# A decoder layer on one core: where the normed result and the queries are transposed

### What is the reference?

```python
x = _layernorm(x + mamba(x))                     # first stage, 16 sequences x 56 tokens, width 512
def _L0_xattn_ref(query, key):                   # key: 16 x 1500 x 512
    a = jnp.einsum('bqd,bkd->bqk', query, key)
    e = jax.nn.softmax(a, axis=-1)
    return jnp.einsum('bqk,bkd->bqd', e, key)
x = _layernorm(x + _L0_xattn_ref(x, ctx_4096))   # the normed result "x2"
# feed forward: base matmul, router over 8 experts, top 2, LoRA of rank 16
x = _layernorm(x + _L0_ffn_ref(x, ...))
```

### What was edited?

The transposes of `x2` move from behind the scores to before block 12 of the 16. The transposes of the next pair's queries move from before the feed forward to behind the transposed probabilities. ScalarE makes all sixteen query copies behind its two copies of the probabilities, where eight stood before them.

```diff
@@ scalar
                 probs_exp(u)
                 if u >= 1:
                     router_exp(u - 1)
-                if u + 1 < PAIRS:
-                    queries(u + 1, (0, 1))
                 probs_evac(u, 1)
                 probs_evac(u, 2)
                 if u + 1 < PAIRS:
-                    queries(u + 1, (2, 3))
+                    queries(u + 1, range(4))
@@ tensor, score(u)
                     elif b == NB // 2:
                         pe.wait_ge(s["kT_set"], 12 * u + 12)
+                    if b == 12:
+                        turn_x2(u - 1)
                     last = score_block(b)
                     if b % 8 == 7:
                         last.then_inc(s["s_mm"], 1)
@@ tensor, the loop over pairs
                 else:
                     score(u)
                 if u >= 1:
-                    turn_x2(u - 1)
-                if u + 1 < PAIRS:
-                    turn_queries(u + 1)
-                if u >= 1:
                     feed_forward(u - 1)
                 for r in range(KR):
                     turn_probs(u, r)
+                if u + 1 < PAIRS:
+                    turn_queries(u + 1)
                 values(u, 0)
```

More of the change, by code:

```diff
@@ L1443, in score_first, with turn_x2 @@
                 last.then_inc(s["s_mm"], 1)
+            def turn_x2(u):
+                pe.wait_ge(s["x2_done"], u + 1)
+                if u == 0:
+                    pe.wait_ge(s["psum_added"], GROUPS * TT)
+                at_least(pe, s["hw_evac"], u)
+                for k in range(KT):
+                    last = tr(misc[:, k * P:(k + 1) * P], x2[:, u % 2, k * P:(k + 1) * P], ident[:])
+                last.then_inc(s["x2_tr"], 1)
             def score(u):
@@ L1457, in score @@
                         last.then_inc(s["s_mm"], 1)
[L1459 to L1466, removed]
             def feed_forward(u):
```

### What does the profiler show before the change?

One profiled execution on the slowest core, in us unless ns is written; L12 is line 12 of the kernel. 1 busy time (PEld: TensorE's weight loads), 2 busy tenths in 40 slices (PEclk: granted clock), 3 DMA queues, 4 the chain that ended last, 5 costly groups with the idle time before them and its releaser, 6 DMA issues.

```text
span 1463.9 us, 29663 instructions
## 1 busy us (share of the span) xinstructions
PE 1416.2 (97%) x12560; PEld 1162.6 (79%) x12560; DVE 988.4 (68%) x1312; ACT 758.2 (52%) x1008; POOL 494.5 (34%) x368
## 2 busy tenths in 40 slices
PE   6999999999999999999999999999999988999995
PEld 5888989898989898988898888888888854545442
DVE  5774768476847684768476747674766596888764
ACT  6784637463756374637463646364636345543340
POOL 5252435242524253415341534243424230111101
PEclk9999999999999999999999999999999999999998
DMA  5431213131312131213121312131212176566600
GB/s 166 130 94 46 85 51 102 44 95 41 99 57 86 41 101 55 86 41 99 59 81 41 100 60 86 47 101 58 74 52 69 73 290 241 195 262 260 185 32 13
DMA packets 53361, 142.57 MB, mean 97 GB/s; under 512 B 9793, under 2 KB 9921, under 8 KB 46967
## 3 DMA queue, kind: packets, MB, share of 16 engines
q1 hardware_dynamic: 51534, 137.01, 28.9%
q0 software_dynamic: 1696, 3.67, 0.8%
HBM read 136.53 MB, written 2.29 MB: 95 GB/s over the span
## 4 chain that ended last, share of the span: by engine, by line
PE 85%; DVE 6%; issue 3%; DMA 2%; ACT 2%; POOL 1%; DVEq 0%; POOLq 0%; ACTq 0%
PE bank L1200 47%; PE bank L1267 20%; PE bank L1244 4%; PE bank L1231 4%; PE bank L1506 3%; PE bank L1422 2%; DVE keysT L956 2%; DMA x1p<-acc 2%; PE bank L1477 2%; DVE conv L829 1%; PE bank L1492 1%; PE bank L1254 1%; PE bank L1473 1%; POOL x1p L487 0%; DVE h_lo L801 0%
## 5 line engine op out<-in xcount | busy, mean ns | idle before, releaser
L1200 PE MATMUL bank<-h_hi,w_hi 128*128 128x448 f32 x1152 | 338.4, 375 | 4.0 <-DVE conv L829 3.9
L434 POOL TENSOR_TENSOR y_lo<-yg,y_hi 128x896 fp32r<-128x896 f32 x63 | 134.2, 2130 | 586.3 <-ACT y_hi L607 551.9
L1200 PE MATMUL bank<-h_lo,w_hi 128*128 128x448 f32 x1152 | 327.8, 366 | 0.0
L1200 PE MATMUL bank<-h_hi,w_lo 128*128 128x448 f32 x1152 | 327.2, 365 | 0.0
L829 DVE SCALAR_TENSOR_TENSOR conv<-bank,conv_w,conv 128x880 f32<-128x880 f32 (+2 forms) x240 | 268.0, 1117 | 86.3 <-ACT conv L580 80.6
L1200 PEld LDWEIGHTS bank<-h_lo,w_hi 128*128 128x128 f32 x1152 | 216.9, 188 | 17.2
L1200 PEld LDWEIGHTS bank<-h_hi,w_lo 128*128 128x128 f32 x1152 | 216.7, 188 | 17.5
L1200 PEld LDWEIGHTS bank<-h_hi,w_hi 128*128 128x128 f32 x1152 | 208.3, 189 | 22.1 <-DVE conv L829 4.7
L876 DVE TENSOR_TENSOR hd_dt<-bank,dt_j 128x512 f32<-128x512 f32 x128 | 82.5, 685 | 208.7 <-PE bank L1231 208.0
L417 POOL TENSOR_TENSOR w_lo<-w_raw,w_hi 128x512 fp32r<-128x512 f32 x144 | 186.1, 1293 | 109.7 <-ACT w_hi L547 108.3
L1267 PE MATMUL bank<-wo_hi,y_hi 128*128 128x512 f32 x420 | 165.2, 393 | 0.0
(11 more groups left out here) (181 smaller groups left out, 1897.3 us busy)
## 6 DMA issues: line engine op xcount, KB each, us to landing
w_raw<-in_w_in SPq DMA_DIRECT2D x144, 256.0 KB, 2.9
decay<-cs_scratch SPq DMA_DIRECT2D x128, 196.0 KB
ring_a<-in_context SPq DMA_DIRECT2D x24, 1024.0 KB, 7.0
ring_b<-in_context SPq DMA_DIRECT2D x21, 1024.0 KB
wo_raw<-in_w_out SPq DMA_DIRECT2D x64, 256.0 KB, 2.7
ring_b<-in_context SPq DMA_DIRECT2D x3, 896.0 KB
acc<-in_x SPq DMA_DIRECT2D x1, 1792.0 KB, 8.9
out<-z POOLq DMA_DIRECT2D x16, 112.0 KB, 2.7
```

What stands on the lines that cost most here:

```text
L434: g_.tensor_tensor(y_lo[:, c % 4, :], yg[:, c % 2, :], y_hi[:, c % 4, :].bitcast(f32), ALU.subtract).then_inc(s["y_low"], 1)
L1200: last = mm(place, w[:, k * P:(k + 1) * P], x[:, k, half * HALF:(half + 1) * HALF], start=(k == 0 and i == 0), stop=(k == KT - 1 and i == 2))
```

### How fast was the old version?

| what | us |
|---|---|
| time, median of 3 (lowest to highest) | 1462.81 (1462.71 to 1463.29) |
| the profiled execution: its time; its span | 1465.61; 1463.9 |
| PE, DVE, ACT, POOL busy | 97%, 68%, 52%, 34% of the span |
| mean granted TensorE clock | 0.992 |
| first pair: start of the query turn (L1314); end of the exponential's sum | 1210.84; 1210.71 |
| start of L1465 to start of L1473, pairs 2 to 8 | 1.34, 1.48, 1.82, 1.35, 1.88, 2.80, 1.34 |
| starts of runs of 16 score weight loads, third pair | 1260.84, 1261.48, 1262.13 |
| transposes alone, third pair: L1314 start to L1473 start | 1268.42 to 1268.92 |

### What happened to the run time?

The kernel needs nearly the same time, 0.32% less.

The changed kernel takes 1458.69 us (median of 6 runs, 1456.23 to 1460.49) against 1463.14 us (6 runs, 1462.71 to 1465.1) for the kernel before in the same comparison. The ratio is 0.9968, 95% interval 0.9956 to 0.998: 4.45 us, or 0.3%, faster. The profiled execution took 1460.49 us, with a span of 1458.7 us (1465.61 and 1463.9 before).

A forecast was written before the change was run, and what follows sets the result against it. TensorE was taken to bound the attention stage; 12.0 us removed, less 5.9 us for turns amid the scores and 2.9 us for query turns, gave 3.2 us less: 1459.6 us, range 1457.6 to 1462.3.

The forecast's parts named there:

- the turn amid the scores: Normed result's four transposes placed within the next scores: 0.49 us plus 0.35 us allowed, 7 x 0.84 = 5.9 us added.
- the forecast 3.2 us: Whole kernel: 12.0 us removed less 5.9 and 2.9 us added, so 3.2 us less, 1459.6 us.
- TensorE's order alone sets the time: Attention stage: TensorE works nearly without gaps, DVE and ScalarE finish ahead, so only changes to TensorE's order were counted.
- The removed part: Between the end of the scores and the feed forward: two turns and their waits, 12.0 us over seven pairs.
- the first pair's transfer wait: First pair, query rows' transfer: 4.1 us whose removal brings nothing, since the exponential ends when the transfer does.
- The added part: TensorE's cost of both turns at their new places: 5.9 us amid the scores and 2.9 us behind the probabilities.
- an allowance of 0.35 us: Per pair, for emptying and refilling the scores around the four transposes: about 0.2 us for an exit, plus re-entry.
- The query turn behind the probabilities: Next pair's query transposes behind the transposed probabilities: 0.49 us six times, 2.9 us added, their transfer long landed.
- no new wait would come: Attention stage: exponential ends 3.5 us after the scores, feed forward needs 4.36 us; query copies start some 12 us before next scores.
- the way to a slower kernel: Query copies end after the next scores could begin: 1 us late in six pairs gives 2.8 us more, 1465.6 us.

### Why was the prediction right in its direction and its size, and where it missed?

The main cause: between the scores and the feed forward stood two waits side by side, one for the transfer of the next queries' rows and one for ScalarE's copy of the turned normed result, and the change takes both out of that place at once. In profiled executions, before, the stretch from the turn of the normed result to the feed forward added to 12.01 us over seven pairs (1.34 to 2.80 us each). After, the feed forward follows the scores directly; the turn amid the scores costs 5.32 us and the query turn at its new place 2.59 us, which leaves 4.1 us saved. The measured difference is 4.45 us, 1463.14 to 1458.69 us, ratio interval 0.9956 to 0.998, or some 2.9 to 6.4 us. So the run times alone can't tell the forecast 3.2 us from 4.1 us; the timelines do.

That both parts are needed was shown on the chip. With the query turn and its copies moved alone the kernel took 1463.51 us against 1463.98 us of before (interval 0.9985 to 1.0002): the transfer waits went, and the copy's wait of 0.69 us stood in every pair behind them. With the turn of the normed result moved alone it took 1464.0 us against the same 1463.98 us (interval 0.9982 to 1.0004): the copy's wait went, and 3.1 us of transfer waits stayed. The two intervals leave at most 2.2 and 2.6 us of gain for one part alone.

Point by point:

- That TensorE's order alone sets the time here was right for the changed kernel: its timeline holds no new wait in pairs 2 to 8. It was not free of conditions. With both turns moved and ScalarE's split of the query copies kept, TensorE waited 1.98 us in each of seven pairs for the copied probabilities, and the kernel took 1482.87 us.
- The removed part, 12.0 us, was right. So was the reading that the first pair's transfer wait of 4.1 us would bring nothing: after the change TensorE waits 4.1 us there for the exponential instead.
- The added part was sized too high. The turn amid the scores was put at 0.84 us, 0.49 us of transposes and an allowance of 0.35 us for emptying and refilling the scores; it took 0.76 us, so the allowance should have been 0.27 us. The query turn behind the probabilities was put at 0.49 us and took 0.43 us net: it starts 1.31 us behind the start of the probabilities' transposes, where the values had started 1.47 us behind it, so part of it fills time that was lost before. Together that is 7.9 us where the prediction had 8.8, so 4.1 us less where it had 3.2. This was the step that missed. The forecast time, 1459.6 us, was 0.9 us above the measured one.
- That no new wait would come held. The exponential's sum was read by 1241.5 us in the second pair and its turned probabilities started at 1242.37 us. The sixteen query copies ran there from 1244.42 to 1253.99 us and the next scores began at 1256.13 us, so the way to a slower kernel, late query copies, had 2.1 us to spare.
- What the prediction did not say is that neither half of the change brings a measurable gain alone. Its sum was right because it compared whole stretches; adding the two waits' rows (3.4 us and 1.2 us outside the first pair and the tail) would have counted only the wait that ended last in each pair and not the one hidden under it.

The profiled spans differ by 5.2 us, 1.1 us more than the reordered stretches give. Of these, the first pair (35.5 us after the change, 36.7 us before) doesn't follow the order: with only the query turn moved it took 36.7 us, though it has the changed order there, and with only the normed result's turn moved 35.6 us, though it has the old one. What it follows is the place where TensorE's clock was low. The granted clock from 1186 to 1204 us and from 1204 to 1216 us was 1.00 and 0.74 before, and 1.00 and 0.75 with only the query turn moved (the two in which this pair was longer); it was 0.91 and 0.86 after the change and with only the normed result's turn moved (the two in which it was shorter). The clock missing times the length, an estimate, comes to much the same (3.4 us before, 3.3 us after, up to 1240 us). But after the change half of it fell amid the first pair's scores, where TensorE waits for the query copies in any case: these waits are 3.3 us in the two with the shorter pair and 4.4 us in the two with the longer. What decides the place is not shown, and neither is the cause of the stalls amid the scores (below).

### What carries over to other kernels?

When two waits end close together at the same place, read the whole stretch from the last useful work to the next, and ask what would still hold the engine if one of them were gone; a change that removes one alone may bring nothing. Work that another engine must answer (a transpose that ScalarE copies) belongs a few blocks ahead of the place that needs the answer, inside a long run of independent matmuls, and it is worth it as long as breaking up that run costs less than the waits. When an operation moves on one in-order engine, move its consumers in the others' order too: here, with the copies left in their old order, the kernel took 18.9 us more than before instead of 4.45 us less.

### What did the runs show of the hardware?

- Four transposes amid the scores cost 0.76 us, and 0.49 us in a row of other 128-wide matmuls. The other 0.27 us lies where TensorE leaves the scores' 32-row tiles and comes back. The Trainium skill's page "TensorEngine Tiling (Array Packing)", under "Key Properties", says that changing the tiling mode drains TensorE; the trace agrees, with up to 0.60 us ahead of each of these turns in which no weights were loaded (3.8 us in seven).
- A wait of 1.98 us can cost nearly as much again. In the kernel with both turns moved and the copies' old order, sixteen matmuls behind four of six such waits took 5.35 us at a mean granted clock of 0.68, part at 1.2 and part at 2.4 GHz, and behind the other two 3.65 us at 1.00. In the fifth pair the clock was 1.00 for the first 0.6 us behind the wait, then 0.50, and again 1.00 before the sixteen were done. The engine had been busy ahead of all of these waits. The Trainium skill's page "TensorE: Matmul & The Clock Gate", in "Part 1: The HAM clock gate", states that "the default state is throttled, and activity releases the throttle"; these rows agree, as the clock fell behind a wait and rose with the engine at work. Why it didn't fall behind the other two isn't shown.
- Scores stall at one place of the program whatever the order: after 213 of the seventh pair's 256 matmuls before, and after 208 of them and the four transposes in the changed kernel. The profile names no releaser.

The timeline of before, then that of after, at the seventh pair:

```profile
1377.00 9.25 PE L1422 MATMUL bank<-keysT,qT 32*64 32x384 f32 x213
1388.09 2.16 PE L1422 MATMUL bank<-keysT,qT 32*64 32x384 f32 x43 [1.84 <-issue]
```

```profile
1382.74 0.89 PE L1420 MATMUL bank<-keysT,qT 32*64 32x384 f32 x16
1384.57 2.18 PE L1420 MATMUL bank<-keysT,qT 32*64 32x384 f32 x48 [0.94 <-issue]
```

The stall was 1.84 us before and 0.94 us after; it was 0.98 us with only the query turn moved, 1.02 us with only the normed result's turn moved, and 0.53 us with both moved and the copies' old order. One execution of each was profiled, so whether its length goes with the order isn't shown. DMA engines were busy for nearly all of the 20 us around it, and in all five a 16 KB transfer of the queue that the profile calls "instruction" lies 1 to 2.5 us ahead of the stall; an execution has 99 of these. That either is the cause wasn't tried.
